# Masked graph attention in fp16 halves: the shift moves from ScalarE to VectorE, and two steps of TensorE change places

**Profiler page.** The page is one execution under the profiler, slowest core; times in us unless marked ns, Lnnn a source line. Parts: engine busy times, 40 slices in busy tenths (PEclk is TensorE's granted clock), DMA queues, the critical chain, the costliest instruction groups (busy, mean ns, idle before and its releaser), DMA issues.

```text
span 628.8 us, 18297 instructions
## 1 busy us (share of the span) xinstructions
PE 586.7 (93%) x6530; PEld 438.3 (70%) x6530; DVE 548.9 (87%) x990; ACT 476.1 (76%) x631; POOL 453.5 (72%) x294
## 2 busy tenths in 40 slices
PE   6986999999999999999999999999999999999973
PEld 4454776777777777777777777777777777777762
DVE  4798999899999999999999999999999999999942
ACT  4556878787778787787778787877787887877771
POOL 1025877888778877787778777887778777887771
PEclk9998999999999999999999999999999999999997
DMA  8999999999999999999999999999999999999662
GB/s 184 210 213 204 185 181 187 175 177 180 189 175 176 185 187 178 172 183 186 181 175 183 181 188 175 175 179 190 176 175 183 185 183 173 183 179 186 119 126 60
DMA packets 285249, 111.39 MB, mean 177 GB/s; under 512 B 266800, under 2 KB 275760, under 8 KB 284720
## 3 DMA queue, kind: packets, MB, share of 16 engines
q1 hardware_dynamic: 276448, 77.61, 65.0%
q0 software_dynamic: 8784, 33.56, 33.9%
HBM read 69.73 MB, written 2.10 MB: 114 GB/s over the span
## 4 chain that ended last, share of the span: by engine, by line
PE 49%; issue 14%; ACT 12%; DVE 11%; DMA 7%; POOL 4%; DVEq 1%; POOLq 0%; SPq 0%; ACTq 0%
PE ps L664 18%; PE ps L674 14%; ACT rows L391 7%; PE ps L680 7%; DVE rows L507 5%; DMA dt_parts<-d_parts 5%; ACT p_hi L397 5%; PE ps L681 4%; DVE mask L494 3%; PE ps L709 3%; POOL resid L320 2%; DMA mask<-in_adj_dram 1%; POOL d_parts L307 1%; PE ps L755 1%; DMA x_rows<-in_x_dram 1%
## 5 line engine op out<-in xcount | busy, mean ns | idle before, releaser
L507 DVE CUSTOM_DVE_ANT_0 rows<-ps,mask 128x1024 f32<-128x1024 f32 x256 | 307.2, 1218 | 37.2 <-PE ps L674 27.8
L391 ACT ACTIVATE rows<-rows,shift,exp_scale 128x2048 f32<-128x2048 f32 x128 | 268.5, 2098 | 0.0
L307 POOL TENSOR_TENSOR d_parts<-rows,d_parts 128x2048 f16<-128x2048 f32 x64 | 262.3, 4098 | 1.8
L397 ACT CAST p_hi<-ps 128x1024 f16<-128x1024 f32 x128 | 129.0, 1008 | 58.9 <-PE ps L674 55.6
L518 DVE TENSOR_TENSOR p_lo<-ps,p_hi 128x1024 f16<-128x1024 f32 x128 | 155.9, 1218 | 16.0 <-ACT p_hi L397 15.7
L664 PE MATMUL ps<-k_split,q_hi 128*128 128x512 f16 x512 | 153.2, 381 | 11.4 <-DVE maxes L507 11.3
L302 POOL CAST d_parts<-rows 128x2048 f16<-128x2048 f32 x64 | 121.2, 1893 | 56.7 <-ACT rows L391 47.5
L664 PE MATMUL ps<-k_split,q_lo 128*128 128x512 f16 x512 | 152.7, 380 | 0.0
L674 PE MATMUL ps<-ident,rows 128*128 128x128 f32 x1024 | 136.9, 277 | 12.8 <-ACT rows L391 11.3
L674 PEld LDWEIGHTS ps<-ident,rows 128*128 128x128 f32 x1024 | 114.5, 141 | 47.2 <-issue 23.0
L680 PE MATMUL ps<-v_split,dt_parts 128*128 128x128 f16 x1024 | 103.8, 220 | 2.4 <-DMA dt_parts<-d_parts 2.4
(11 more groups left out here) (65 smaller groups left out, 441.1 us busy)
## 6 DMA issues: line engine op xcount, KB each, us to landing
x_cols<-in_adj_dram POOLq DMA_DIRECT2D x58, 512.0 KB, 6.7
mask<-in_adj_dram POOLq DMA_DIRECT2D x3, 1024.0 KB, 8.9
x_rows<-in_x_dram SPq DMA_DIRECT2D x4, 512.0 KB, 5.7
out_dram<-normed SPq DMA_DIRECT2D x32, 64.0 KB, 5.7
q_hi<-dt_parts SPq DMA_DIRECT2D x4, 256.0 KB, 11.7
q_lo<-dt_parts SPq DMA_DIRECT2D x4, 256.0 KB, 13.7
dt_parts<-d_parts SPq DMA_TRANSPOSE x64, 8.5
q_hi<-dt_parts SPq DMA_DIRECT2D x4, 192.0 KB, 5.2
```

Source lines behind the costliest of these rows:

```text
L307: nc.gpsimd.tensor_tensor(d_parts[:, h, 1, :], rows[:, h, SEND_COLS], d_parts[:, h, 0, :], ALU.subtract)\
L391: nc.scalar.activation(rows[:, h, c], rows[:, h, c], ACT.Exp, bias=shift[:, h:h + 1], scale=exp_scale[:, :], accum_out=sums[:, par, h, par ...
L397: nc.scalar.copy(p_hi[:, s % 4, :], turned_probs).then_inc(hi_ready, 1)
L507: nc.vector.tensor_tensor_reduce(out=rows[:, h, c], in0=wide_scores(par), in1=mask[:, tile_par, c], scale=1.0, scalar=2 * MASKED, op0=ALU. ...
```

**Starting point.**

- time, median of 3 runs (lowest, highest): 630.46 us (629.88, 631.44)
- profiled execution, its own time: 630.46 us
- profiled execution, its span: 628.8 us
- PE busy: 586.7 us (93%)
- DVE busy: 548.9 us (87%)
- ACT busy: 476.1 us (76%)
- POOL busy: 453.5 us (72%)
- granted TensorE clock, mean: 0.992 of full speed

**Computes.**

```python
def _layernorm(x, axis=-1, eps=1e-05): ...          # (x - mean) / sqrt(var + eps)

# x: (4096, 128) f32, adj: (4096, 4096) int32, all weights (128, 128), 2 heads of 64
q = (x @ Wq).reshape(N, HEADS, DH)
k = (x @ Wk).reshape(N, HEADS, DH)
v = (x @ Wv).reshape(N, HEADS, DV)
scores = jnp.einsum('nhd,mhd->hnm', q * SCALE, k)
scores = jnp.where(adj[None, :, :] > 0, scores, NEG_INF)
attn = jax.nn.softmax(scores, axis=-1)
sat = jnp.einsum('hnm,mhd->nhd', attn, v).reshape(N, V_DIM)
out = jnp.concatenate([sat[:2048] @ weightr, sat[2048:] @ weightd], axis=0) + bias
x = _layernorm(x + jax.nn.leaky_relu(out, negative_slope=0.01), axis=-1)
```

**Modification.**

`shift_of` leaves the program of ACT and becomes a tensor_scalar of DVE, behind `top_of` (and `add_eps`) at the end of the slot. `offset_of` moves on DVE from behind the fourth take of the odd slot to between its second and third take. On PE `attend_turned(2 * unit, ...)` now stands ahead of the turn of the next unit and no longer behind it.

```diff
@@ -378,12 +378,6 @@
 
         @block.scalar
         def _(act):
-            def shift_of(unit, h):
-
-                act.wait_ge(tops_ready, unit + 1)
-                nc.scalar.activation(shift[:, h:h + 1], top[:, h:h + 1], ACT.Copy, bias=LIFT, scale=neg_scale[:, :])\
-                  .then_inc(shifts_ready, 1)
-
             def exps(unit, h, par, part):
 
                 act.wait_ge(shifts_ready, unit + 1)
@@ -441,8 +435,6 @@
                         dst = v_split[:, c * BLOCKS:(c + chunks) * BLOCKS, :, 0, :].rearrange("p t h d -> p (t h) d")
                         nc.scalar.mul(dst, src.rearrange("p (a d) -> p a d", d=DH), factors[:, 2:3]).then_inc(hi_split, 1)
                 elif n in exp_at:
-                    if exp_at[n] == 1:
-                        shift_of(0, 0)
                     exps(0, 0, 0, exp_at[n])
             act.wait_ge(k_placed_second, 16 * 2)
 
@@ -450,8 +442,6 @@
                 for k, h, r, unit, tile, end in slots(p, last):
                     started = not (first and r == 0)
                     more = not (last and k == 3)
-                    if more:
-                        shift_of(unit + 1, 1 - h)
                     upper_turn(2 * unit, 2 * k)
                     if h == 1 and started:
                         sat_copy(tile - 1)
@@ -512,6 +502,12 @@
 
                 wait_apart(dve, scores_taken, WIDE * (unit + 1))
                 nc.vector.tensor_reduce(top[:, h:h + 1], maxes[:, h, :], AX.X, ALU.max).then_inc(tops_ready, 1)
+
+            def shift_of(unit, h):
+
+                wait_apart(dve, tops_ready, unit + 1)
+                nc.vector.tensor_scalar(shift[:, h:h + 1], top[:, h:h + 1], neg_scale[:, :], LIFT, ALU.mult, ALU.add)\
+                  .then_inc(shifts_ready, 1)
 
             def lower_turn(n, s):
                 dve.wait_ge(hi_ready, n + 1)
@@ -603,7 +599,9 @@
                     mask_max(n, n, h, 0, 0, j, None)
                     if n == WIDE - 1:
                         top_of(0, 0)
+                        shift_of(0, 0)
             top_of(1, 1)
+            shift_of(1, 1)
 
             for part in range(2):
                 mask_half(1, 1, part)
@@ -627,6 +625,8 @@
                     elif h == 1:
                         invert_sums(tile, r)
                     take(1)
+                    if h == 1 and not first:
+                        offset_of(tile - 2, r)
                     take(2)
                     if h == 0 and not first:
                         statistics(tile - 2, r)
@@ -634,12 +634,12 @@
                     take(3)
                     if h == 0 and not first:
                         mean_variance(tile - 2, r)
-                    elif h == 1 and not first:
-                        offset_of(tile - 2, r)
                     if not end:
                         top_of(unit + 2, h)
                     if h == 0 and not first:
                         add_eps(tile - 2, r)
+                    if not end:
+                        shift_of(unit + 2, h)
 
             pair(0, True, False)
             pair(1, False, False)
@@ -791,9 +791,9 @@
                         attend_sent(unit - 1, 1 - h, tile - 1 + h, 1)
                     if not (last and k >= 1):
                         score(g + WIDE, 0, 1 - h, tile + 1 + h, ORDER[0])
+                    attend_turned(2 * unit, 2 * k, unit, tile, h)
                     if not (last and k == 3):
                         turn(2 * unit + 2, 2 * k + 2, unit + 1, 1 - h)
-                    attend_turned(2 * unit, 2 * k, unit, tile, h)
                     if h == 0 and begun:
                         turn_sat(tile - 1)
```

**Predicted.** The even slot's chain through VectorE (9.18 us) and TensorE's own work in the odd slot (9.01 us) were taken as bounds: 18.2 instead of 17.75 us per tile, +0.43 us times about 29 tiles, +12.5 us, 642.5 us, range 634 to 647.

**Effect.** Slower: a run takes 1.1% more time than it did.

The changed kernel takes 638.3 us (median of 4 runs, 637.47 to 638.71), the kernel before 630.73 us on the same chip. The ratio is 1.0109, with a 95% interval of 1.009 to 1.0128: 1.1% slower by the ratio, 7.6 us by these medians, where 12.5 us were forecast. (The medians alone would give 1.0120; all 23 recorded runs of the changed kernel have a median of 637.47 us.) Timed once more, the same two kernels gave 1.0103 (1.0069 to 1.0137).

A forecast was written before the change was run, and what follows sets the result against it.

The forecast's parts named there:

- The swap lengthens the even slot: Even slot on TensorE: attend_turned (0.68 us), put ahead of the turn, joins the turn-to-turn chain, 8.50 to 9.18 us.
- a wait for ScalarE in the odd slot: TensorE, before the odd slot's second turn: attend_turned ahead of the turn covers this wait, winning about 0.24 us per tile.
- The shift on VectorE: Before VectorE's first take of the even slot: the moved shift falls into 0.89 us of idle time, nearly free.

**Why the prediction was right in direction and too large by five microseconds.**

**The main cause.** The kernel became 7.6 us slower (638.3 against 630.73 us) because each of its three parts (two steps of TensorE swapped, one small operation, the shift, moved from ScalarE to VectorE, and another, `offset_of`, moved on VectorE) lengthened one stretch of dependent work or delayed its start. It runs from one turn of TensorE (eight transposes of a part of a row) through VectorE's takes (it reads a block of scores into the row that the turn has read) and the scores behind them to the next turn, and it ends last in the even slot (h = 0, the first half of a tile). VectorE's share of the chain that ended last grew from 11% to 25% of the span. That stretch is the bound: with only VectorE's loop over pairs written out as straight code, the changed kernel took 625.81 us, 11 us less than the changed kernel on the same chip (636.84 us), although every tensor operation stayed. Per two tiles, from the traces:

| kernel | tiles, us | two tiles, over before |
|---|---|---|
| before | 17.75, 17.82 | |
| swap of TensorE's steps alone | 17.83, 17.92 | +0.18 |
| shift on VectorE alone | 17.75, 18.00 | +0.18 |
| both | 17.83, 18.02 | +0.28 |
| both, and `offset_of` moved (the change) | 17.83, 18.15 | +0.41 |
| the change, VectorE's loop written out | 17.51, 17.51 | -0.55 |

The swap and the shift together cost less than their sum (0.28 and not 0.36 us); why was not tested. Over tiles 6 to 30 the +0.41 us make 5.0 of the 6.4 us between the two profiled spans; the tiles ahead of them make 2.2 us, and the steps before the first and behind the last give back 0.8 us. Timed on one chip beside the kernel before (631.05 us), the swap alone took 633.7 us and the shift alone 633.96 us.

**The swap lengthens the even slot: right in kind.** The prediction said that the products with v, put ahead of the turn, would come onto the chain from turn to turn in the even slot, and cover a wait for ScalarE in the odd slot. Both happened. TensorE's wait for ScalarE (6.3 us from 100 to 560 us) is gone, and its wait for VectorE grew from 5.7 to 9.7 us with the swap alone and to 13.0 us with the whole change.

**Its size: wrong.** The even slot was to grow from 8.50 to 9.18 us and the odd one to shrink from 9.25 to 9.01 us, put down as +0.43 us a tile (its terms give 0.68 - 0.24 = 0.44). With the change the even slot is 8.99 us (9.31 us at the loop's branch) and the odd one 8.84 us. The swap alone gives +0.09 us a tile. The mis-sized term is the turn behind the removed wait, which the prediction took to hold up the chain as long after the swap as before. A turn that began after a wait held it for 1.11 us, and one that follows the products without a pause for 0.92 us, so the wait for ScalarE cost 0.19 us beyond its own 0.24 us: that is the even slot's 0.18 us from turn to score (5.92 to 5.74 us). The transposes themselves hardly got faster: TensorE's timeline, whose ends are modelled, gives the group 1.09 us behind the wait and 1.07 us behind the products, but there it starts at 319.60 us, 0.16 us before the products ahead of it end. In the odd slot the turn at its head took 0.91 us and not 0.98, and the transposes of the weighted sum, now right behind it, 0.45 us and not 0.53, which makes 0.15 of the 0.17 us there.

**The shift on VectorE was called nearly free: wrong.** It was to fall into 0.89 us that VectorE stood idle before its take. In one tile of two it did: with the shift alone moved, the tiles away from the loop's branch stayed at 17.75 us. In the tile where the loops branch back, VectorE's branch and loop counting lie in that idle time: 0.70 us passed between the shift's end and the next take, and the shift alone cost 0.18 us per two tiles. The profile's label on that idle time named TensorE, which in the trace with the shift alone had finished its turn 0.46 us before the take, more than the 0.29 us by which a take followed such a turn in the kernel before.

**The place of `offset_of` was not costed.** With this operation put back in its old place in the changed kernel, behind VectorE's last take of the odd slot, the tiles at the loop's branch went from 18.15 to 18.02 us. In its old place it had filled 0.2 us in which the next operation had to wait for its maxima anyway.

**The start was not seen.** Near 50 us, ahead of the steady part, ScalarE without its shift finishes the exponentials of unit 1 (the second half of the first tile) earlier, and GpSimd begins its cast 0.21 us earlier, at 50.08 us. The second of two operations with which VectorE prepares a tile's mask, 0.69 us long before, now lasts 2.66 us, until after the cast. TensorE stands idle for 5.44 us where it was 3.46 us, its granted clock is 0.53 from 55 to 60 us, where it was 0.99, and the first tile, from its first copy on ScalarE to that of the next tile, takes 23.71 us instead of 20.77 us. With unit 1's shift alone put back on ScalarE the mask operation took 0.69 us and TensorE's wait 3.46 us again, and from a common mark ahead of the first tile to its end it was 29.35 us, with 31.84 us in the changed kernel and 29.39 us in the kernel before. That experiment moves the shift off VectorE and onto ScalarE at once; that ScalarE's earlier end is the cause rests on the two traces, where the mask operation starts 0.07 us earlier and the cast 0.21 us earlier. The Trainium skill, SBUF — State Buffer, section "SBUF: two separate sides", says that VectorE and GpSimd have one pair of ports in common, an exclusive lock: of a GpSimd operation and a VectorE operation in a mode that uses two ports, whichever starts first keeps it for the whole instruction, and the other blocks fully. The traces agree with the blocking: the mask operation waits out the subtraction of 4.08 us and the cast of 1.90 us, each time to about 0.55 us beyond its end. They do not show who was first: by its recorded start the mask operation that lost (49.88 us) began 0.20 us before the cast (50.08 us), and the one that won in the kernel before (49.95 us) 0.34 us before it (50.29 us), so a recorded start is not enough to tell who gets the ports.

**What is open.** The kernel before with VectorE's loop written out was not run, so the 625.81 us (0.9924 of the kernel before) say nothing on whether the change would be a gain there. How the extra cost of the loop divides between its branch, its waits and the increments beside them was not measured either. Nor was the size of the start's part settled in timed runs: with unit 1's shift on ScalarE the ratio was 1.0078, and for the change 1.0103 and 1.0109 in other sets of runs, with intervals that overlap.

That the time lay within the range of 634 to 647 us is in part luck: the swap alone cost 2.65 us of the 12.5 us forecast for it, and parts that were missed (start, loop branch, `offset_of`) made up for about half of the rest.

**What to carry to other kernels.**

Before putting an operation into an engine's idle time, look in the chain of waits for what the engine's own sequencer does there: a loop's branch and the counting beside waits fill idle time that the profile ascribes to another engine. A wait removed from a matmul chain is worth more than its own length if the group behind it can then overlap the matmuls ahead. And an engine that is relieved starts its successors earlier: check which other engine's gap they then close.

**What the runs showed of the hardware that was not expected.**

- A rolled loop on VectorE is not free when VectorE's stretch is on the chain: written out, the same operations follow each other with 0.15 us less in one place (from the start of `active` to that of the take 0.21 us, with the loop 0.36 us), and the kernel takes 625.8 and not 636.8 us.
- A group of eight transposes holds the chain for 0.92 us behind other matmuls, which it overlaps by 0.16 us, and for 1.11 us when TensorE had to wait before it.
- A bf16 mask operation of 128x2048 takes 0.69 us alone, and 2.66 to 3.28 us when it meets a GpSimd operation. It can lose even when its record starts 0.20 us before GpSimd's.
- Where the mask operation came first, GpSimd's cast took 2.10 us instead of 1.89 us.
- The tile times in the loop repeat to 0.01 us between the two profiled executions of the changed kernel, while whole times of one kernel spread by up to 8 us (623.66 to 631.80 us with the loop written out): in the profiles the scatter is at the start and in single waits for a transposing DMA of up to 5.8 us.
